# One attention and routed-expert layer: the router's logits taken from the sum before its layer norm, one turn earlier, and the attention's turns rearranged

### Which function is being tuned?

```python
x = x + xattn(layernorm(x), ctx, ctx)      # x: 16 x 128 x 256; ctx: 16 x 128 x 64
x = x + ffn(layernorm(x))

def xattn(q, k, v):                        # 32 query heads of 8, 8 key heads: 4 query heads to each
    scores = einsum('bkgsd,bktd->bkgst', qh, kh) / sqrt(8)
    return einsum('bkgst,bktd->bkgsd', softmax(scores), vh)

def ffn(x):                                # 2048 rows, 32 experts, the best 4 of each row
    probs = softmax(x @ router_w.T)
    rw, sel = top_k(probs, 4)
    rw = rw / rw.sum(-1)
    for gw, uw, dw, e in experts:          # each 96 wide
        w_tok = sum(where(sel == e, rw, 0))
        acc += w_tok * ((silu(x @ gw.T) * (x @ uw.T)) @ dw.T)

def layernorm(x): return (x - mean(x)) / sqrt(var(x) + 1e-5)
```

### Which lines change?

Several things are changed together. The router's transposes and logits read x + attention itself instead of its layer norm; the mean is taken out by DVE with one more operation ("centre", logits minus mean times the column sums of the router's weights), and the deviation multiplies the four kept logits. The router's transposes and logits are done for batch b-1 in turn b and its choice and places for batch b-2 one turn earlier than before (offsets -2 and -3 become -1 and -2). The steps of a turn are rearranged on all engines, so that the router's two transposes stand beside the sums of values, and the PSUM banks of the query transposes are shared otherwise. The splitting and joining of the keys of groups 1 to 3 goes from DVE to POOL, and the statistics of x of those groups are made in other turns. PE's turns are written out instead of being a loop. Matmuls that only keep PE busy are placed otherwise. The diff, cut to its core:

```diff
@@ -57,10 +57,16 @@
 RING = 8
 WEIGHT_STEPS = 8
 DOWN_PARTS = 16
-DOWN_HIGH_AT = {(B, 7): range(0, 3), (B + 1, 2): range(3, 4)}
-BUSY_AT = {(B, 3): 3, (B, 4): 2, (B, 6): 2, (B + 1, 0): 3, (B + 1, 4): 2, (B + 1, 6): 3}
+DOWN_HIGH_AT = {(B, 5): range(0, 3), (B + 1, 2): range(3, 7)}
+BUSY_AT = {(B, 0): 3, (B, 2): 6, (B, 5): 2, (B, 7): 4}
 TABLE_FIRST = 13
-NORMS_AT = {0: 2, UNROLL - 1: 3}
+STATS, AGGRS, NEWTON = ("stats0", "stats1", "stats2", "stats3"), ("aggr0", "aggr1", "aggr2", "aggr3"), ("sq", "corr", "rstd", "shift")
+NORMS_AT = {}
+for turn, chunk in ((-1, 1), (0, 2), (1, 3)):
+    NORMS_AT.update({(turn, u): [(chunk, STATS[u])] for u in range(4)})
+    NORMS_AT[turn, 4] = [(chunk, name) for name in AGGRS]
+    NORMS_AT[turn, 5] = [(chunk, "ve")]
+    NORMS_AT[turn, 7] = [(chunk, name) for name in NEWTON]
 RESULTS_FROM = FIRST_PAGES + RING + TOP_K
...
         hot = sb("hot", [P, 2, TOP_K, E], BF16)
         at = sb("at", [P, TOP_K, E])
+        wneg, z = cst[:, C_START:C_START + E], at[:, 0, :]
...
-        qt_ps = [ps[:, n, :] for n in (0, 1)]
+        qexp_ps = [ps[:, n, :] for n in (0, 1)]
+        qmax_ps, back_ps = ps[:, 1, :], ps[:, 0, :]
...
-        choose_v = Steps(sem("choose_v"), "top idx hot")
+        choose_v = Steps(sem("choose_v"), "centre top idx hot")
         tops_kept = sem("tops_kept")
+        sums_t, wneg_v = sem("sums_t"), sem("wneg_v")
...
             def queries_for_max(b, q):
-                pe.wait_ge(query_p.sem, query_p.at("blank", b))
-                if live(b.plus(-3)):
-                    pe.wait_ge(divide_v.sem, divide_v.at(f"att{q}", b.plus(-3)))
-                transpose_q(b, q, qmax_t)
+                if q == 0:
+                    pe.wait_ge(query_p.sem, query_p.at("blank", b))
+                if q:
+                    pe.wait_ge(qmax_copied, b.times(NQ, q))
+                elif live(b.plus(-2)):
+                    pe.wait_ge(qexp_copied, b.times(NQ, -NQ))
+                elif live(b.plus(-1)):
+                    pe.wait_ge(qmax_copied, b.times(NQ))
+                transpose_q(b, q, qmax_ps, qmax_t)
 
             def queries_for_exp(b, q):
                 pe.wait_ge(max_taken, b.times(KVH, G * (q + 1)))
-                if live(b.plus(1)):
-                    pe.wait_ge(qmax_copied, b.times(NQ, NQ + q + 1))
-                else:
-                    pe.wait_ge(divide_v.sem, divide_v.at(f"att{q}", b.plus(-2)))
-                transpose_q(b, q, qexp_t)
+                if q:
+                    if live(b.plus(1)):
+                        pe.wait_ge(qmax_copied, b.times(NQ, 2 * NQ))
+                    else:
+                        pe.wait_ge(qexp_copied, b.times(NQ))
+                elif live(b.plus(-2)):
+                    pe.wait_ge(divide_v.sem, divide_v.at("att1", b.plus(-2)))
+                elif live(b.plus(-1)):
+                    pe.wait_ge(qexp_copied, b.times(NQ, 1 - NQ))
+                transpose_q(b, q, qexp_ps[q], qexp_t)
...
             def transpose_sums(b, q):
                 pe.wait_ge(sums_copied, b.times(NQ, q + 1))
-                if live(b.plus(1)):
-                    pe.wait_ge(qexp_copied, b.times(NQ, NQ + q + 1))
+                if q:
+                    pe.wait_ge(divide_v.sem, divide_v.at("att0", b))
+                elif live(b.plus(1)):
+                    pe.wait_ge(qexp_copied, b.times(NQ, NQ + 1))
+                else:
+                    pe.wait_ge(divide_v.sem, divide_v.at("att1", b.plus(-1)))
                 for g in range(G):
-                    last = nc.tensor.transpose(qt_ps[q][:, g * S:(g + 1) * S], otrans[:, q, g * S:(g + 1) * S], ident)
+                    last = nc.tensor.transpose(back_ps[:, g * S:(g + 1) * S], otrans[:, q, g * S:(g + 1) * S], ident)
                 last.then_inc(sums_back, 1)
 
             def route_transpose(b):
-                pe.wait_ge(xn2_ready, b.times(1, 1))
+                pe.wait_ge(x2_added, b.times(1, 1))
                 if live(b.plus(-1)):
                     pe.wait_ge(place_v.sem, place_v.at("at", b.plus(-1)))
                     pe.wait_ge(hist_kept, b.times(1))
                 for c in range(CH):
-                    last = nc.tensor.transpose(xnt_ps[:, c * P:(c + 1) * P], slotrow[:, b.slot, c * P:(c + 1) * P], ident)
+                    last = nc.tensor.transpose(xnt_ps[:, c * P:(c + 1) * P], row_of(x2, b)[:, c * P:(c + 1) * P], ident)
                 last.then_inc(xnt_done, 1)
 
             def route_logits(b):
                 pe.wait_ge(xnt_copied, b.times(1, 1))
+                if not live(b.plus(-1)):
+                    pe.wait_ge(wneg_v, 1)
                 for c in range(CH):
                     last = nc.tensor.matmul(logit_ps, xnt[:, c, :], rt[:, c, :], start=c == 0, stop=c == CH - 1)
                 last.then_inc(logits_done, 1)
@@ -608,22 +633,23 @@
                         do(sum_values, b.plus(-1), 1)
                     if u == 1:
                         do(queries_for_exp, b, 1)
-                        do(route_rank, b.plus(-3))
+                    if u == 2:
+                        do(transpose_sums, b.plus(-1), 1)
+                        do(route_rank, b.plus(-2))
                     if u == 3:
                         do(queries_for_max, b.plus(2), 0)
-                        do(transpose_sums, b.plus(-1), 1)
-                    if u == 4:
-                        do(route_transpose, b.plus(-2))
                     if u == 5:
+                        do(route_transpose, b.plus(-1))
                         do(sum_values, b, 0)
                     if u == 6:
                         do(queries_for_exp, b.plus(1), 0)
-                        do(route_logits, b.plus(-2))
+                    if u == 7:
+                        do(route_logits, b.plus(-1))
                         do(queries_for_max, b.plus(2), 1)
                     if b.k == -1:
                         keep_busy(1, pv_ps)
                     if (b.k, u) in BUSY_AT:
-                        if (b.k, u) == (B, 3):
+                        if (b.k, u) == (B, 0):
                             pe.wait_ge(max_taken, KVH * B)
                         keep_busy(BUSY_AT[(b.k, u)], max_ps[0])
 
@@ -631,7 +657,11 @@
             keep_busy(BUSY_FIRST, pv_ps)
             pe.wait_ge(const_in, 16)
             pe.wait_ge(router_in, 16)
-            attention(pe, turn)
+            for c in range(CH):
+                last = nc.tensor.matmul(logit_ps, ones, rt[:, c, :], start=c == 0, stop=c == CH - 1)
+            last.then_inc(sums_t, 1)
+            for k in range(-3, B + 3):
+                turn(Idx(0, k))
...
+            def high_keys():
+
+                dve.wait_ge(k_in[0], 16)
...
 
                 def w(name):
                     dve.wait_ge(inc, choose_v.at(name, b))
+                if name == "centre":
+                    dve.wait_ge(logits_done, b.times(1, 1))
+                    if not live(b.plus(-1)):
+                        dve.wait_ge(wneg_v, 1)
+                    dve.wait_ge(norm2_v.sem, norm2_v.at("aggr", b))
+                    if live(b.plus(-1)):
+                        alone(dve)
+                        dve.wait_ge(inc, choose_v.at("idx", b.plus(-1)))
+                    nc.vector.scalar_tensor_tensor(z, wneg, mv2[:, 0:1], logit_ps, ALU.mult, ALU.add).then_inc(inc, 1)
                 if name == "top":
-                    dve.wait_ge(logits_done, b.times(1, 1))
+                    w("centre")
                     if live(b.plus(-2)):
                         alone(dve)
                         dve.wait_ge(tops_kept, b.times(2, -2))
                     alone(dve)
-                    nc.vector.max(top[:, b.k % 2, :], logit_ps).then_inc(inc, 1)
+                    nc.vector.max(top[:, b.k % 2, :], z).then_inc(inc, 1)
                 if name == "idx":
                     w("top")
                     alone(dve)
-                    nc.vector.max_index(topidx[:, b.k % 2, :], top[:, b.k % 2, :], logit_ps).then_inc(inc, 1)
+                    nc.vector.max_index(topidx[:, b.k % 2, :], top[:, b.k % 2, :], z).then_inc(inc, 1)
                 if name == "hot":
                     w("idx")
...
@@ -866,7 +895,8 @@
                 if not b.first:
                     alone(dve)
                     dve.wait_ge(scattered[b.slot], b.turns(16 * TOP_K))
-                nc.vector.tensor_copy(row_of(tops, b), top[:, b.k % 2, 0:TOP_K]).then_inc(tops_kept, 1)
+                dve.wait_ge(norm2_v.sem, norm2_v.at("rstd", b))
+                nc.vector.tensor_scalar(row_of(tops, b), top[:, b.k % 2, 0:TOP_K], rstd2[:, :], None, ALU.mult).then_inc(tops_kept, 1)
                 nc.vector.tensor_copy(slotrow[:, b.slot, H:H + TOP_K], topidx[:, b.k % 2, 0:TOP_K]).then_inc(tops_kept, 1)
...
@@ -901,44 +931,38 @@
 
                 b1, b2, b3 = b.plus(-1), b.plus(-2), b.plus(-3)
                 for u in range(KVH):
-                    if u == 7:
+                    if u == 0:
+                        do(choose, b2, "centre")
```

(134 more changed lines are left out.)

### What did one profiled run look like?

The page is one execution under the profiler, slowest core; times in us unless marked ns, Lnnn a source line. Parts: engine busy times, 40 slices in busy tenths (PEclk is TensorE's granted clock), DMA queues, the critical chain, the costliest instruction groups (busy, mean ns, idle before and its releaser), DMA issues.

```text
span 357.0 us, 10170 instructions
## 1 busy us (share of the span) xinstructions
PE 318.1 (89%) x2157; PEld 241.2 (68%) x2158; DVE 279.7 (78%) x1104; ACT 259.1 (73%) x705; POOL 213.7 (60%) x270
## 2 busy tenths in 40 slices
PE   0888988999999999999979979999999989989950
PEld 0654555566665666666545779999998978979940
DVE  7899999888888888888565677777657885877774
ACT  1458888798999999998856457777776765767840
POOL 1433323667766666665677137777776674776770
PEclk9999999999999999999995999999999998999995
DMA  7869811222676897611222546556677797677744
GB/s 245 209 174 316 285 31 45 79 91 88 204 204 207 241 315 228 207 50 61 78 77 108 146 137 186 182 183 194 208 223 223 257 283 249 207 234 217 215 130 139
DMA packets 45895, 63.84 MB, mean 179 GB/s; under 512 B 9619, under 2 KB 36382, under 8 KB 45856
## 3 DMA queue, kind: packets, MB, share of 16 engines
q1 hardware_dynamic: 37936, 46.07, 44.8%
q0 software_dynamic: 7632, 17.07, 13.0%
q10 hardware_dynamic: 288, 0.26, 0.2%
HBM read 37.93 MB, written 27.53 MB: 183 GB/s over the span
## 4 chain that ended last, share of the span: by engine, by line
PE 59%; DVE 12%; issue 11%; POOL 7%; DMA 7%; ACT 1%; POOLq 1%; DVEq 0%; SPq 0%; ACTq 0%
PE ps L672 13%; PE ps L534 9%; PE ps L557 7%; PE ps L544 6%; PE ps L666 5%; PE ps L509 4%; POOL slots L1294 4%; DVE qrow L788 4%; DMA results<-probs,dest 3%; PE ps L693 3%; PE ps L566 3%; PE ps L690 3%; PE ps L678 2%; PE ps L691 2%; DMA x<-x_in_dram 2%
## 5 line engine op out<-in xcount | busy, mean ns | idle before, releaser
L1346 POOL DMA_INDIRECT results<-probs,dest x95 | 100.2, 1055 | 49.3 <-issue 25.2
L788 DVE TENSOR_REDUCE qrow<-ps 128x4 fp32r<-128x512 f32 x128 | 86.1, 684 | 9.4 <-PE ps L534 8.6
L1294 POOL DMA_INDIRECT slots<-slotrow,pos x64 | 64.6, 1009 | 40.4 <-issue 23.7
L1142 ACT ACTIVATE probs<-ps 128x512 f32<-128x512 f32 x128 | 75.2, 601 | 7.0 <-PE ps L544 6.3
L672 PE MATMUL ps<-guw,probs 128*128 (+1 forms) x380 | 78.6, 330 | 0.0
L534 PE MATMUL ps<-scoring 128*128 128x512 f32 x128 | 59.7, 466 | 4.7 <-DVE qrow L788 3.6
L672 PEld LDWEIGHTS ps<-guw,probs 128*128 128x128 f32 x380 | 60.1, 192 | 0.2 <-ACT probs L1231 0.2
L544 PE MATMUL ps<-scoring 128*128 128x512 f32 x128 | 51.2, 402 | 0.0
L534 PEld LDWEIGHTS ps<-scoring 128*128 128x128 f32 x128 | 23.9, 187 | 38.5 <-DVE qrow L788 25.8
L1058 DVE TENSOR_TENSOR probs<-probs,ps 128x96 f32<-128x96 f32 x95 | 24.0, 253 | 31.0 <-ACT probs L1215 27.1
L1221 ACT COPY probs<-ps 128x256 f32<-128x256 f32 x95 | 35.3, 372 | 13.4 <-PE ps L693 7.9
(11 more groups left out here) (125 smaller groups left out, 623.1 us busy)
## 6 DMA issues: line engine op xcount, KB each, us to landing
krows<-slots SPq DMA_DIRECT2D x95, 132.0 KB
qrow<-results SPq DMA_DIRECT2D x15, 512.0 KB
guw<-gate_up SPq DMA_DIRECT2D x16, 384.0 KB
slots<-cst SPq DMA_DIRECT2D x4, 1056.0 KB, 10.3
dw<-down SPq DMA_DIRECT2D x8, 384.0 KB
krows<-ctx_k SPq DMA_DIRECT2D x4, 512.0 KB, 4.9
x<-x_in_dram SPq DMA_DIRECT2D x4, 512.0 KB, 5.9
xn<-x_by_group SPq DMA_DIRECT2D x16, 128.0 KB, 2.1
```

What stands on the lines that cost most here:

```text
L788: nc.vector.reduce_max(qrow[:, b.slot, q, g, :, 3, 0], max_ps[u % 2].rearrange("p (j t) -> p j t", t=S), AX).then_inc(max_taken, 1)
L1142: nc.scalar.activation(probs[:, h, :], exp_ps[h % 2], ACT.Exp, scale=SCALE).then_inc(exp_taken, 1)
L1294: nc.gpsimd.indirect_dma_start(slots, bass.IndirectOffsetOnAxis(pos[:, b.slot, k:k + 1], 0), slotrow[:, b.slot, :], None).then_inc(scatter ...
L1346: nc.gpsimd.indirect_dma_start(results, bass.IndirectOffsetOnAxis(dest[:, t.slot:t.slot + 1], 0), yout[:, t.slot, :], None, bounds_check=N ...
```

### What were the times without the change?

| what | value |
|---|---|
| time, median of 3 runs | 357.05 us (356.07 to 357.33) |
| the profiled execution's own time | 358.88 us |
| its span | 357.0 us |
| PE busy | 318.1 us (89%) |
| DVE busy | 279.7 us (78%) |
| ACT busy | 259.1 us (73%) |
| POOL busy | 213.7 us (60%) |
| granted PE clock, mean of the span | 0.968 |

### Did it help?

The edit cost 7.5% of the run time.

The changed kernel takes 384.01 us (median of 4 runs, 383.53 to 385.8) against 357.19 us before in the same comparison. The ratio is 1.0745, with a 95% interval from 1.0667 to 1.0822: it is slower by 26.8 us, not faster by 7.4. The profiled execution has a span of 381.8 us, 24.8 us over that of before.

What follows compares the result with a forecast made beforehand. It took PE to bound steady attention turns, DVE the first turns and POOL's scatters the stretch after the last. Terms -5.0 - 2 - 1.4 + 1 = -7.4 us gave 349.6 us, range 344.5 to 355.

Steps and rivals of the forecast that it cites:

- small stalls: Step 5 of attention turns: PE's router transpose waits for POOL's addition; division about a us earlier, so 1 us lost in all.
- the slower case: Attention turns: the addition stays late and PE waits 1 us in each of 15 turns, 363.7 us; chance of slower 0.08.
- The early turns: First attention turns: key splitting leaves DVE, the limit there, and PE becomes the limit; estimated 2 us less over three turns.
- the written-out turns: PE's attention turns, written out in place of a loop: may add a little to the gain; no size given.
- The hand-over: From attention to experts, after the last turn: four POOL scatters fewer are left, 4 x 1.26 = 5.0 us less.
- The plain fp32 group: Steady attention turns on PE: one matmul group fewer between scores, 0.1 us in each of some 14 turns, 1.4 us less.

### Why was the prediction wrong?

The forecast was 349.6 us; 384.0 us were measured. It gave a slower kernel a chance of 0.08, at 363.7 us if PE waited for the late addition. That wait came, so the weight was much too low; the second wait and the gap were not in the prediction.

**The main cause: PE's work in a turn was put in front of its suppliers.** A steady turn of attention, the stretch in which PE was full, went from 9.45 to 11.1 us (from one turn's sums of values in step 5 to the next turn's). Over the eleven turns from turn 4 to turn 15 this is 16.7 of the 24.8 us between the two profiled spans. PE loses 0.79 us in step 2, where the transposes of the second half wait for DVE's division of the first half (one shared PSUM bank), and 0.93 us in step 5, where the router's transposes wait for an addition that starts 0.28 us after DVE's division and takes 0.72. With the router's transposes reading a sum that was already there (that of the batch before, as much work) and ScalarE's copy of the counts one step earlier, the kernel took 377.0 us; with the PSUM banks as before on top, 370.9 us. So undoing the two waits gave back 13.1 us, and that much is shown. In the profile of that last kernel the eleven steady turns are 6.4 us longer than before the change in place of 16.7, and the start with the early turns 4.4 in place of 7.1. The banks alone gave nothing clear of noise (383.7 us). The trace shows two reasons: the transposes then waited for ScalarE's copy of the queries, 0.6 in place of 0.79 us, and in the profiled execution, the slowest of four, one early turn ran longer at the lower clock. That the transposes meet this wait because they were also moved from step 3 to step 2, and that the move costs the remaining 0.6 us of a turn, is read from the trace alone.

**The step that failed: "The rearranged DVE turn brings the division forward by about a us, so I expect small stalls, 1 us in all."** This was the term for PE's waits in the sum. The prediction compared the start of the addition in the old timeline, 139.56, with PE's scores of step 5, 138.25, which is 1.3 us to make up before the addition even began. Its 0.73 us had to fit in too: PE was ready for the router's transposes at 138.91, and the addition ended at 140.29, so 1.4 us had to be made up. It credited the new order with about 1 us and did not price the shared bank at all. Measured from PE's scores of step 5, the addition came forward by 0.6 us (from 1.31 to 0.68 us after them), although PE had by then already lost 0.79 us in step 2. In place of 1 us in all, the two waits are 1.7 us in each steady turn. The price of the slower case, 1 us in each of 15 turns, was near the 0.93 us of the wait that it named, and short of the 1.6 us by which a turn grew.

**The early turns: wrong sign.** An estimated 2 us less was forecast for moving the keys from DVE to POOL. Start and early turns (up to the sums of values of turn 4) together are 7.1 us longer. The two waits above are in these turns as well: with both undone, 4.4 us were left. The move was priced on the engine that lost the work only. On POOL the two parts take 2.85 and 2.37 us where DVE needed 0.68 and 1.28, and they stand ahead of the same addition that PE now waits for; at 39.87 us it follows the join directly, and before that the chain of waits runs through the keys of two turns. One DVE operation of 4 elements in each partition took 2.21 us against 0.23, ending within 0.01 us of POOL's join. And the granted clock of the stretch from 40 to 60 us fell to 0.83 of full speed (it is the lower of its two levels, 1.2 GHz, for part of the time): it was 0.56 from 50 to 55 us, after 5 us in which PE was busy for 3.08. These three are read from the trace; no run put the keys back alone, so how the 4.4 us divide between them, and what the layer norm's statistics in other turns add, stays open. The Trainium skill, SBUF — State Buffer, section "SBUF: two separate sides", says that VectorE and GpSimd share a pair of SBUF ports, and that a GpSimd operation and a VectorE operation in a two-port mode, or one with two SBUF inputs against GpSimd's reads, lock each other out for a whole instruction. The end times at 51.80 and 51.79 us agree with it. VectorE's maxima of scores, which read PSUM, took 0.66 and 0.67 us beside an earlier join, no longer than elsewhere.

**The gap of 6.1 us: not seen at all.** Once, at the end of turn 7, DVE stands for 6.1 us at its jump back to the loop's start, and PE's sums of values in step 5 of turns 7 and 8 stand 17.6 us apart in place of 11.1. With DVE's turns written out the kernel took 378.9 us, 5.1 us less, and the gap was gone; so the jump is its cause. Before the change DVE had the same loop of four turns, and no gap: it went on within 0.3 us. The prediction spoke only of the written-out turns, which are PE's, as something that "may add a little", and not of DVE's loop. The Trainium skill, Runtime: NRT & Kernel Launch, section "Instruction fetch mechanics", says that a taken branch whose target has left a small window of instructions must fetch it first. The idle time at the jump agrees with that, and so do three packets of instructions in the 6.1 us of the gap, where the kernel before had none around its jump; for which engine they were the profile does not say. Why the earlier loop did not pay was not measured. Its body had fewer instructions, and whether that or where it begins decides stays open.

**The hand-over: nearly right.** Four scatters fewer were to save 5.0 us. From the sums of values in step 5 of turn 15 to the start of the last scatter it is 17.2 us in place of 21.9, so 4.6 us less. 1.2 us of them were given back behind it: 0.8 until the pages were issued, as the last scatter took 1.71 us in place of 0.96, and 0.4 because 28 matmuls that keep PE busy ended after the pages could have begun. The net is 3.5 us.

**The plain fp32 group: not seen.** One group of plain fp32 matmuls less in a turn was to save 1.4 us, 0.1 in each turn. With both waits undone a steady turn took 10.15 us, 0.6 of them lost in step 2; the 9.55 left are no less than the 9.45 before.

The sum of the parts: +16.7 for the steady turns, +6.1 for the gap, +7.1 at the start, -3.5 in the hand-over, and -1.6 in the experts, which took 152.3 to 154.6 us in the five profiled kernels with the change and the same code of experts.

### What carries over to other kernels?

When work moves a turn earlier in a software pipeline, follow its operand back through every engine to the instruction that makes it, and put the end of that chain, not its start, beside the time at which the waiting engine is ready; a bank or buffer that becomes shared needs the same sum. Removing one of several waits that stand close together may give nothing: here the next supplier was ready only 0.2 us before the one removed. So test them together. Work moved to an engine with slack costs what that engine needs for it, and what stands behind it in that engine's order is late by as much.

### What did the runs show of the hardware that was not expected?

The jump back of a loop of VectorE cost 6.1 to 6.4 us in each of the four profiled kernels that had it in this form, with three packets of instructions inside the gap each time, and nothing in a kernel with nearly the same loop; written out it cost nothing. The GpSimd join of 128x1024 fp32 took 2.37 us, and its scaled copy to fp32r 2.85 us against 0.68 us for the plain copy on VectorE. A VectorE operation on 128x4 elements took 2.21 us beside that join, ten times its usual time.
